# Cross-attention block: cleared rows by GpSimd, x and context laid out by partition, key slots copied in four parts

## The chip, the cores and the metric

The kernel runs on one core of one Trainium2 chip. The metric is the device time of one launch in microseconds (us). Arrays are rearranged on the host before the launch, which isn't part of the time.

## The reference

A cross-attention block with an MLP, for 16 batches of 256 query tokens and 64 context tokens, width 128, 16 heads of 8, hidden size 512, all in float32:

```python
xq = layer_norm(x, qn_w, qn_b)
ctx = layer_norm(context, cn_w, cn_b)
q = (xq @ q_w).reshape(B, N, H, D)
kv = (ctx @ kv_w).reshape(B, M, 2, H, D)
k, v = (kv[:, :, 0], kv[:, :, 1])
attn = jnp.einsum('bnhd,bmhd->bhnm', q, k) * scale
attn = jnp.where(xa_mask[:, None, :, :], neg, attn)
attn = jax.nn.softmax(attn, axis=-1)
out = jnp.einsum('bhnm,bmhd->bnhd', attn, v).reshape(B, N, C) @ proj_w + proj_b
x = x + out
h = layer_norm(x, n2_w, n2_b)
return x + jax.nn.gelu(h @ fc1_w + fc1_b, approximate=False) @ fc2_w + fc2_b
```

## The kernel before

The program is written out by engine, with every semaphore by hand. Everything stays in SBUF: x is `xs`, 32 tiles of 128 tokens x 128 channels, context is `cs`, 8 such tiles.

**Loads.** SyncE (SP) issues, in order: a small identity (L250), context (L251), x tiles 0 to 7 (L252), vectors and identity (L253, L254, semaphore `ld_v`), the masks twice (L255, L256), the first 512 weight columns (L257, `ld_w`), x tiles 8 to 15 (L258), the MLP weights (L259, `ld_f`), x tiles 16 to 31 (L260). In the arrays x and context, a token's row of 512 bytes is contiguous and the rows of one partition are not neighbours. GpSimd issues four more loads (L336 to L339).

**Head.** VectorE takes statistics of context and of x tiles 0 to 7, forms folded weights and normalised context (`cn`, L697), ScalarE and TensorE make the keys, and `khl` holds each key as a high part (L463, `k_hi`) and a low part (L723, `k_split`), in two halves of 512 columns (8 batches each). `key_slots(n)` (L269) has SP copy half n of `khl` into `ks`, SBUF to SBUF, four DMAs of 256 KB: each puts the 128 rows of a part into one group of 32 partitions. `ks_loaded[n]` counts them.

**Per batch.** `slots(b, turn)` has SP wait for `qhi_done`, issue qm <- qhl (L278), two qs <- qhl, wait for `qlo_done` and issue two more qs (L282); five DMAs of 128 KB. There are four buffers `qm` and `qs`. `qm[turn]` has 128 rows: 0 to 31 are the query, 64 to 127 the mask (256 KB, `copy_mask`, L207, by SP for batches 0 to 3, by ScalarE's queue from 4 on), and 32 to 63 zeros, apart from the row maxima that L500 later writes to 16 of them. GpSimd spreads keys of a batch into `km` (L355) and `kbd` (L363).

TensorE's loop has `scores_for_max` three batches ahead in part, `scores`, `numerator` and `denominator` one behind, `project` two behind. `scores_for_max(b, 0)` is where it waits for batch b's keys (`km_done`) and for `qm_loaded[turn]`, which counts the DMAs into that `qm`. In `step(1)`, the call with b = 3 comes behind two `scores` calls of batch 1 and ahead of everything else; in `step(2)` the same holds for b = 4.

**The order on SP's queue** once the loads are issued: wait for `zero_km` (VectorE's zeroing of `km`), zero rows of `qm` 0 and 1 (`zero_place`, L289, 128 KB each, 32 rows of 4 KB), wait for the mask and `copy_mask` 0 and 1, `key_slots(0)`, `zero_place` 2 and 3, `slots` 0 and 1, `copy_mask` 2 and 3, `slots(2)`, `key_slots(1)`, `slots(3)`, then a loop of `slots` for 4 to 15, then the stores of the result. GpSimd's queue: its four loads, then w1 (L343) once `ld_f` and `ld_v` are there, then it waits for `ks_loaded[0]` before `km` of batch 0.

The last third of the time is the MLP (`mlp`, chunks of four tiles), which the change doesn't touch.

Of the kernel before, what the change touches and what calls it, by code (L numbers as in the profile page):

```python
# [28 lines left out]
F32 = mybir.dt.float32  # L29
# [5 lines left out]
P = 128  # L35
B, N, M, C = 16, 256, 64, 128
# [10 lines left out]
NT = B * TB  # L47
NC = B * M // P
XC = (0, 8, 16, NT)
NPAIR = H // 2  # L50

RX, RM = R, R + 2 * H
# [13 lines left out]
def xattn_block(nc, x, ctx_in, mask, mask_t, weights, vecs, rows, ident_in, hsel_in, vsel_in,  # L66
                rsel_in, ident_m_in, out):
    stack = ExitStack()
    with stack:
        def sb(name, shape, dt):  # L70
            return stack.enter_context(nc.sbuf_tensor(name, shape, dt))

        def sem(name):
            return stack.enter_context(nc.semaphore(name))
# [12 lines left out]
        xs = sb("xs", [P, NT, C], F32)  # L87
# [12 lines left out]
        cs = sb("cs", [P, NC, C], F32)  # L100
# [32 lines left out]
        qm = [sb(f"qm{p}", [P, G, N], F32R) for p in range(4)]  # L133
        km = [sb(f"km{p}", [P, G, HG, M], F32R) for p in range(2)]
# [20 lines left out]
        ld_w, ld_f, ld_v, ld_c, ld_k, ld_t, ld_m = (  # L155
            sem("ld_w"), sem("ld_f"), sem("ld_v"), sem("ld_c"), sem("ld_k"), sem("ld_t"), sem("ld_m"))
        ld_x = [sem(f"ld_x{n}") for n in range(3)]
# [5 lines left out]
            sem("var_ready"), sem("lnv_done"), sem("seed_ready"), sem("scales_ready"))  # L163
        cn_ready, ct_tr, ct_ready, ct_twice, k_mm, k_hi, k_split = (
            sem("cn_ready"), sem("ct_tr"), sem("ct_ready"), sem("ct_twice"), sem("k_mm"), sem("k_hi"), sem("k_split"))
        ks_loaded = [sem(f"ks_loaded{n}") for n in range(2)]
        v_mm, v_ready, mask_ready, pb_ready = sem("v_mm"), sem("v_ready"), sem("mask_ready"), sem("pb_ready")
        w1_done, w1_hi, w1_split = sem("w1_done"), sem("w1_hi"), sem("w1_split")
        xn_done, xt_tr, xt_done, q_mm, qhi_done, qlo_done = (
# [1 line left out]
        qs_loaded = [sem(f"qs_loaded{p}") for p in range(4)]  # L171
        qm_loaded = [sem(f"qm_loaded{p}") for p in range(4)]
        ld_i, ident_spread = sem("ld_i"), sem("ident_spread")
        zero_rsel, zero_km, ones_set = sem("zero_rsel"), sem("zero_km"), sem("ones_set")
        km_done, kbd_done, vbd_done, xb_done = sem("km_done"), sem("kbd_done"), sem("vbd_done"), sem("xb_done")
        s_mm, s_red, mct_tr, mct_done = sem("s_mm"), sem("s_red"), sem("mct_tr"), sem("mct_done")
        t_mm, exp_done, od_mm, rden_done, on_done, pj_mm, x1_done, st2_done = (
# [22 lines left out]
        def value(eng, v):  # L200

            return v if isinstance(v, int) else eng.snap(v)
# [25 lines left out]

        def copied_for_max(b, turn):

            return 8 * (b - turn) + 48


        def chunk_steps(eng, step, first=0):
# [9 lines left out]
        @block.sync  # L244
        def _(sp):

            for par in range(2):
                sp.sem_inc(yo_free[par], 16)
            xv = x.rearrange("b (t p) c -> p (b t) c", p=P)
            sp.dma_start(ident_m[RM:P, :], ident_m_in).then_inc(ld_i, 16)  # L250
            sp.dma_start(cs[:, :, :], ctx_in.rearrange("(u e) m c -> (e m) u c", e=2)).then_inc(ld_c, 16)  # L251
            sp.dma_start(xs[:, 0:XC[1], :], xv[:, 0:XC[1], :]).then_inc(ld_x[0], 16)  # L252
            sp.dma_start(vec[:, :], vecs).then_inc(ld_v, 16)  # L253
            sp.dma_start(ident[:, :], ident_in).then_inc(ld_v, 16)  # L254
            sp.dma_start(mkw[:, :, :], mask).then_inc(ld_k, 16)  # L255
            sp.dma_start(mktw[:, :], mask_t).then_inc(ld_t, 16)  # L256
            sp.dma_start(w[:, 0:W1], weights[:, 0:W1]).then_inc(ld_w, 16)  # L257
            sp.dma_start(xs[:, XC[1]:XC[2], :], xv[:, XC[1]:XC[2], :]).then_inc(ld_x[1], 16)  # L258
            sp.dma_start(w[:, W1:WCOLS], weights[:, W1:WCOLS]).then_inc(ld_f, 16)  # L259
            sp.dma_start(xs[:, XC[2]:XC[3], :], xv[:, XC[2]:XC[3], :]).then_inc(ld_x[2], 16)  # L260

            def key_slots(n):


                cols = slice(512 * n, 512 * n + 512)
                for part, done in enumerate((k_hi, k_split)):
                    sp.wait_ge(done, n + 1)
                    for s in (part, part + 2):
                        sp.dma_start(ks[R * s:R * s + R, :, cols].bitcast(F32), khl[:, part, cols].bitcast(F32))\  # L269
                          .then_inc(ks_loaded[n], 16)  # L270

            def slots(b, turn):


                for part, done in enumerate((qhi_done, qlo_done)):
                    sp.wait_ge(done, b + 1)
                    if part == 0:
                        sp.dma_start(qm[turn][0:R, :, :].bitcast(F32), qhl[turn % 2][:, 0, :].bitcast(F32))\  # L278
                          .then_inc(qm_loaded[turn], 16)
                    for s in range(2):  # L280
                        at = R * (2 * part + s)
                        sp.dma_start(qs[turn][at:at + R, :, :].bitcast(F32), qhl[turn % 2][:, part, :].bitcast(F32))\  # L282
                          .then_inc(qs_loaded[turn], 16)


            sp.wait_ge(zero_km, 2)

            def zero_place(turn):
                sp.dma_start(qm[turn][RX:RM, :, :].rearrange("p g n -> p (g n)").bitcast(F32),  # L289
                             km[0][RX:RM, :, :, :].rearrange("p g h m -> p (g h m)").bitcast(F32))\  # L290
                  .then_inc(qm_loaded[turn], 16)

            for b in range(2):
                zero_place(b)
            sp.wait_ge(mask_ready, 1)
            for b in range(2):
                copy_mask(sp, b, b)
            key_slots(0)
            for b in range(2, 4):
                zero_place(b)  # L300
            for b in range(2):
                slots(b, b)
            for b in range(2, 4):
                copy_mask(sp, b, b)
            slots(2, 2)
            key_slots(1)
            slots(3, 3)
            with sp.Fori(0, B // 4 - 1) as t:
                for e in range(4):
                    slots(4 * t + e + 4, e)  # L310

            ov = out.rearrange("b (t p) c -> p (b t) c", p=P)

            def store(j, par):
                first, ready = value(sp, CH * j), value(sp, j + 1)
                sp.wait_ge(y_done, ready)
                sp.dma_start(ov[:, ds(first, CH), :], yo[par][:, :, :]).then_inc(yo_free[par], 16)

            with sp.Fori(0, NCH // 2 - 1) as t:
                store(2 * t, 0)  # L320
                store(2 * t + 1, 1)
            store(NCH - 2, 0)

            for half in range(2):
                sp.wait_ge(y_done, NCH + half)
                t = CH // 2 * half
                sp.dma_start(ov[:, NT - CH + t:NT - CH + t + CH // 2, :], yo[1][:, t:t + CH // 2, :])\
                  .then_inc(yo_free[1], 16)

            sp.wait_ge(yo_free[0], 16 * (NCH // 2) + 16)  # L330
            sp.wait_ge(yo_free[1], 16 * (NCH // 2) + 32)
# [3 lines left out]
        def _(pool):  # L335
# [2 lines left out]
            pool.dma_start(vsel[:, :, :], vsel_in).then_inc(ld_m, 16)  # L338
            pool.dma_start(rsel[RX:RM, :, :], rsel_in.bitcast(F32R)).then_inc(ld_m, 16)  # L339

            pool.wait_ge(ld_f, 16)
            pool.wait_ge(ld_v, 32)
            nc.gpsimd.tensor_tensor(w1[:, :], w[:, W1:W1 + HID], vec[:, 4:5].to_broadcast([P, HID]), ALU.mult)\  # L343
# [3 lines left out]
            def project_bias(b):  # L347

                nc.gpsimd.tensor_tensor(
                    x1[:, ds(TB * b, TB), :], xs[:, ds(TB * b, TB), :],  # L350
                    pb[:, :].unsqueeze(1).to_broadcast([P, TB, C]), ALU.add).then_inc(xb_done, 1)
# [17 lines left out]
            def prepare(b, par):  # L369

                pool.wait_ge(t_mm, 4 * (b - 1))
                if not isinstance(b, int) or b + 1 < B:
                    k_for_max(b + 1, 1 - par)
                k_slots(b, par)

            def prepare_v(b, par):

                wait(pool, od_mm, b - 1)
                nc.gpsimd.tensor_tensor(
                    vbd[par][:, :, :, :],  # L380
                    vraw[:, ds(b, 1), :].rearrange("p o (q r) -> p (o q) r", q=G).unsqueeze(2)
                    .to_broadcast([P, G, 2, R]),
                    vsel[:, :, :].unsqueeze(1).to_broadcast([P, G, 2, R]), ALU.mult).then_inc(vbd_done, 1)
# [18 lines left out]
            prepare(2, 0)  # L402
            prepare_v(1, 1)
            project_bias(1)
            pool.wait_ge(ks_loaded[1], 64)
            with pool.Fori(0, (B - 4) // 2) as t:
                prepare(2 * t + 3, 1)
                prepare_v(2 * t + 2, 0)
                project_bias(2 * t + 2)
                prepare(2 * t + 4, 0)  # L410
                prepare_v(2 * t + 3, 1)
                project_bias(2 * t + 3)
            prepare(B - 1, 1)
            prepare_v(B - 2, 0)
            project_bias(B - 2)
# [474 lines left out]
        def _(pe):  # L890
# [132 lines left out]
            pe.wait_ge(k_split, 2)  # L1023
            pe.wait_ge(ident_spread, 1)
            pe.wait_ge(zero_km, 2)
            pe.wait_ge(zero_rsel, 1)
            for k in range(4):
                scores_for_max(0, k, 0)
# [156 lines left out]
    return ident, hsel, vsel, rsel, np.eye(M, dtype=np.float32)  # L1185


def by_slot_row(w):


    return w.reshape(C, G, R).transpose(0, 2, 1).reshape(C, C)
# [30 lines left out]
```

## Time and profile before

| | |
|---|---|
| median of 3 runs | 217.16 us (215.64 to 218.31) |
| the profiled execution, its own time | 215.99 us |
| its span, first to last instruction | 214.2 us |
| TensorE busy | 176.4 us (82%) |
| VectorE, ScalarE, GpSimd busy | 129.9, 120.7, 98.1 us |
| DMA, mean rate | 112 GB/s, 23.93 MB |

The span is 1.8 us shorter than the profiled execution's time. Busy shares are means over three stages that differ: a head of some 32 us in which TensorE has little to do, the attention loop to about 140 us, the MLP to the end. In a row of the trace, SPq and ACTq are the queues on which SyncE and ScalarE issue DMAs, PE is TensorE, POOL is GpSimd, DVE is VectorE, ACT is ScalarE. L892 is TensorE's helper `mm`.

### The profile page before, as it was taken

To read this page: it belongs to the slowest core of one execution; us is meant where nothing else is said; L and a number is where in the kernel's file an instruction comes from. 1 tells how busy PE (TensorE), PEld (TensorE's weight loads), DVE (VectorE), ACT (ScalarE), POOL (GpSimd) and SP (SyncE) were. 2 spreads that over 40 slices of the span, in tenths; PEclk is the share of its full clock that TensorE was granted. 3 is DMA by queue.
4 is the path that set the end of the run, shared out by engine and by line. 5 is a ranking of instruction groups with operands and counts; after the bars stand their busy time and mean duration, and the time that the engine had idled before them with its cause. 6 is when DMAs were issued, how large, how long until landed. Compare 5 with 4: busy or idle time off the path is not lost.

```text
span 214.2 us, 4526 instructions
## 1 busy us (share of the span) xinstructions
PE 176.4 (82%) x1500; PEld 146.6 (68%) x1500; DVE 129.9 (61%) x350; ACT 120.7 (56%) x245; POOL 98.1 (46%) x82
## 2 busy tenths in 40 slices
PE   0045819890699999999997898989989999999984
PEld 0033409890677778887776766866669889998884
DVE  4489836695356788677777766866768722432111
ACT  6135431773177778777776574673589753355400
POOL 5002039674098777789775785832004221022200
PEclk9999999998599999999999999999999999999999
DMA  4999998399847667875665752500000110111102
GB/s 115 233 338 233 226 213 183 94 141 125 133 121 158 132 145 140 171 166 135 125 131 132 171 122 63 117 0 0 5 0 0 52 50 8 41 49 52 49 21 77
DMA packets 26224, 23.93 MB, mean 112 GB/s; under 512 B 2320, under 2 KB 23952, under 8 KB 26208
## 3 DMA queue, kind: packets, MB, share of 16 engines
q1 hardware_dynamic: 22784, 20.28, 41.9%
q10 hardware_dynamic: 3264, 3.15, 8.0%
q0 software_dynamic: 160, 0.30, 0.9%
q8 instruction: 9, 0.15, 0.3%
q14 instruction: 7, 0.06, 0.1%
HBM read 4.32 MB, written 2.10 MB: 30 GB/s over the span
## 4 chain that ended last, share of the span: by engine, by line
PE 73%; DVE 8%; DMA 8%; issue 6%; ACT 3%; SPq 1%; POOL 1%; DVEq 0%; ACTq 0%; POOLq 0%
PE bank L892 68%; DMA ks<-khl 4%; DMA ident<-in_ident 4%; PE bank L925 2%; PE bank L951 2%; PE bank L1094 2%; DVE cn L697 1%; POOL km L355 1%; DVE stats L667 1%; DVE x L745 1%; ACT L602 1%; ACT pt L611 1%; DVE stats L762 0%; ACT xn L470 0%; DVE on L756 0%
## 5 line engine op out<-in xcount | busy, mean ns | idle before, releaser
L355 POOL TENSOR_TENSOR km<-ks,hsel 32x1024 fp32r<-32x1024 f32 x16 | 30.1, 1885 | 38.5 <-PE bank L892 25.9
L737 DVE TENSOR_REDUCE mc<-bank 128x8 f32<-128x512 f32 x64 | 40.8, 682 | 11.2 <-PE bank L892 11.2
L892 PE MATMUL bank<-km,qm 128*128 128x256 f32 x128 | 28.8, 335 | 14.7 <-issue 10.1
L552 ACT ACTIVATE pt<-bank 128x512 f32<-128x512 f32 x64 | 36.7, 597 | 5.9 <-PE bank L892 5.5
L892 PE MATMUL bank<-qs,kbd 128*128 128x256 f32 x128 | 34.7, 299 | 1.5 <-ACT vraw L532 0.6
L892 PE MATMUL bank<-qm,rsel 128*128 128x256 f32 x128 | 32.7, 283 | 0.0
L611 ACT ACTIVATE pt<-bank,b 128x512 f32<-128x512 f32 x32 | 21.8, 690 | 19.3 <-PE bank L892 19.2
L892 PEld LDWEIGHTS bank<-km,qm 128*128 128x128 f32 x128 | 20.4, 204 | 17.2 <-issue 16.2
L424 POOL TENSOR_TENSOR cs<-x,row 128x512 f32<-128x512 f32 x8 | 10.3, 1290 | 45.1 <-DVE cn L843 31.7
L892 PEld LDWEIGHTS bank<-w,pt 128*128 128x128 f32 x256 | 29.7, 192 | 1.6 <-issue 1.0
L892 PE MATMUL bank<-w,pt 128*128 128x128 f32 x256 | 29.9, 275 | 0.9 <-DVE cn L843 0.9
L363 POOL TENSOR_TENSOR kbd<-ks,hsel 128x1024 fp32r<-128x1024 f32 x16 | 30.2, 1886 | 1.0 <-PE bank L892 1.0
L892 PE MATMUL bank<-qs,w1hl 128*128 128x512 f32 x96 | 26.3, 409 | 0.8 <-DVE qs L835 0.8
L892 PEld LDWEIGHTS bank<-qs,kbd 128*128 128x128 f32 x128 | 24.6, 193 | 2.8 <-ACT vraw L532 0.8
L892 PEld LDWEIGHTS bank<-qm,rsel 128*128 128x128 f32 x128 | 24.6, 192 | 0.0
L892 PEld LDWEIGHTS bank<-qs,w1hl 128*128 128x128 f32 x96 | 16.8, 189 | 4.3 <-DVE qs L835 1.0
L745 DVE TENSOR_TENSOR x<-x,bank 128x256 f32 (+1 forms) x16 | 6.7, 421 | 17.7 <-PE bank L892 17.7
L892 PE MATMUL bank<-pt,vbd 128*32 128x256 f32 x256 | 17.1, 385 | 0.4 <-DVE on L756 0.4
L843 DVE TENSOR_TENSOR cn<-bank,cs 128x512 f32<-128x512 f32 x7 | 4.8, 692 | 20.5 <-PE bank L892 20.5
L892 PE MATMUL bank<-pt,vsel 128*32 128x256 f32 x256 | 16.8, 379 | 0.0
L470 ACT ACTIVATE xn<-xs,shift,rstd 128x128 f32<-128x128 f32 (+1 forms) x32 | 14.1, 494 | 3.4 <-DVE shift L662 2.7
L494 ACT ACTIVATE lnd<-bank 128x256 f32<-128x256 f32 x16 | 6.1, 384 | 16.4 <-PE bank L892 14.4
(92 smaller groups left out, 273.6 us busy)
## 6 DMA issues: line engine op xcount, KB each, us to landing
qs<-qhl SPq DMA_DIRECT2D x64, 128.0 KB, 3.9
qm<-maskt ACTq DMA_DIRECT2D x12, 256.0 KB, 3.9
ks<-khl SPq DMA_DIRECT2D x8, 256.0 KB, 6.9
qm<-qhl SPq DMA_DIRECT2D x16, 128.0 KB, 2.8
out<-cn SPq DMA_DIRECT2D x7, 256.0 KB, 2.3
xs<-in_x SPq DMA_DIRECT2D x2, 512.0 KB, 8.1
qm<-maskt SPq DMA_DIRECT2D x4, 256.0 KB, 6.3
cs<-in_ctx SPq DMA_DIRECT2D x1, 512.0 KB, 5.6
```

The costliest lines, as they stand in the source:

```text
L355: nc.gpsimd.tensor_tensor(km[par][0:R, :, :, :], ks[0:R, :, ds(M * b, M)].bitcast(F32).unsqueeze(2).to_broadcast([R, G, HG, M]), hsel[0:R, ...
L363: nc.gpsimd.tensor_tensor(kbd[par][:, :, :, :], ks[:, :, ds(M * b, M)].bitcast(F32).unsqueeze(2).to_broadcast([P, G, HG, M]), hsel[:, :].u ...
L424: nc.gpsimd.tensor_tensor(x1b[par][:, :, :], x1[:, ds(CH * j, CH), :], row[:, 1:2, :].to_broadcast([P, CH, C]), ALU.add).then_inc(x1b_done, 1)
L470: last = nc.scalar.activation(xn[par][:, t, :], xs[:, ds(TB * b + t, 1), :].squeeze(1), ACT.Identity, bias=shift[:, ds(NC + TB * b + t, 1) ...
L494: nc.scalar.activation(lnd[:, :], nd[:, N:2 * N], ACT.Ln).then_inc(ln_done, 1)
L552: nc.scalar.activation(pt[par][:, 2 * k:2 * k + 2, :], t_bank[k % 2][:, :].rearrange("p (j n) -> p j n", j=2), ACT.Exp, scale=SCALE).then_ ...
L611: nc.scalar.activation(gl[par][:, k, :], s_bank[k][:, :], ACT.Gelu, bias=b1[:, k:k + 1])\
L737: nc.vector.tensor_reduce(mc[par][:, t, RX + 8 * half:RX + 8 * half + 8], s_bank[k][:, :].rearrange("p (h m) -> p h m", m=M), AX.X, ALU.ma ...
L745: nc.vector.tensor_tensor(x1[:, ds(TB * b, TB), :], x1[:, ds(TB * b, TB), :], pj[:, 0:N].rearrange("p (t c) -> p t c", t=TB), ALU.subtract ...
L843: nc.vector.tensor_tensor(yo[par][:, :, :], t_bank[par][:, :].rearrange("p (t c) -> p t c", t=CH), x1b[par][:, :, :], ALU.add).then_inc(y_ ...
L892: return nc.tensor.matmul(o, lhsT, rhs, start=start, stop=stop, **kw)
L925: last = nc.tensor.transpose(misc[:, P * t:P * t + P], xn[par][:, t, :], ident[:, :])
```

## The change

- The DMAs `zero_place` are gone, and with them SP's wait for `zero_km`. GpSimd clears rows 32 to 63 of the four `qm` with memsets, behind its four loads; it waits for them itself, and TensorE waits for `zero_qm` once, ahead of the first `scores_for_max`. `copied_for_max` counts 32 in place of 48.
- x and context are rearranged on the host so that each partition's rows are neighbours: a load of 8 tiles is 4 KB contiguous a partition.
- `key_slots` copies 256 columns (4 batches), in four parts of four DMAs of 128 KB: part 0 where half 0 was, part 1 where half 1 was (behind `slots(2)`), parts 2 and 3 behind `slots(3)`, ahead of `slots(4)`. GpSimd waits for part 1 where it waited for half 1, and for parts 2 and 3 ahead of its loop, which begins four batches later (two calls of `two` stand ahead of it).

```diff
         def copied_for_max(b, turn):
 
-            return 8 * (b - turn) + 48
+            return 8 * (b - turn) + 32
...
-            xv = x.rearrange("b (t p) c -> p (b t) c", p=P)
             sp.dma_start(ident_m[RM:P, :], ident_m_in).then_inc(ld_i, 16)
-            sp.dma_start(cs[:, :, :], ctx_in.rearrange("(u e) m c -> (e m) u c", e=2)).then_inc(ld_c, 16)
-            sp.dma_start(xs[:, 0:XC[1], :], xv[:, 0:XC[1], :]).then_inc(ld_x[0], 16)
+            sp.dma_start(cs[:, :, :], ctx_in).then_inc(ld_c, 16)
+            sp.dma_start(xs[:, 0:XC[1], :], x[:, 0:XC[1], :]).then_inc(ld_x[0], 16)
...
             def key_slots(n):
-                cols = slice(512 * n, 512 * n + 512)
+                cols = slice(256 * n, 256 * n + 256)
                 for part, done in enumerate((k_hi, k_split)):
-                    sp.wait_ge(done, n + 1)
+                    sp.wait_ge(done, n // 2 + 1)
...
-            sp.wait_ge(zero_km, 2)
-
-            def zero_place(turn):
-                sp.dma_start(qm[turn][RX:RM, :, :].rearrange("p g n -> p (g n)").bitcast(F32),
-                             km[0][RX:RM, :, :, :].rearrange("p g h m -> p (g h m)").bitcast(F32))\
-                  .then_inc(qm_loaded[turn], 16)
-
-            for b in range(2):
-                zero_place(b)
...
             key_slots(0)
-            for b in range(2, 4):
-                zero_place(b)
...
             slots(2, 2)
             key_slots(1)
             slots(3, 3)
+            key_slots(2)
+            key_slots(3)
...
+            for turn in range(4):
+                nc.gpsimd.memset(qm[turn][RX:RM, :, :].rearrange("p g n -> p (g n)").bitcast(F32), 0.0)\
+                    .then_inc(zero_qm, 1)
+
+            pool.wait_ge(zero_qm, 4)
             pool.wait_ge(ld_f, 16)
...
             pool.wait_ge(ks_loaded[1], 64)
-            with pool.Fori(0, (B - 4) // 2) as t:
...
+            two(2)
+            two(4)
+            pool.wait_ge(ks_loaded[2], 64)
+            pool.wait_ge(ks_loaded[3], 64)
+            with pool.Fori(0, (B - 8) // 2) as t:
+                two(2 * t + 6)
...
             pe.wait_ge(zero_km, 2)
+            pe.wait_ge(zero_qm, 4)
...
+def by_partition(rows, tiles):
+
+    return rows.reshape(tiles, P, C).transpose(1, 0, 2)
```

## Rows read from the trace of the kernel before

**Rows 1.** The span and the granted TensorE clock of the core.

```profile
core 0: 214.2 us, clock 0.984
```

**Rows 2.** The chain that ended last, in order: start us, us, what.

```profile
3.45 7.84 DMA ident<-in_ident
...
20.57 0.67 DVE khl L723
...
21.85 8.24 DMA ks<-khl
...
32.37 3.75 PE bank L892 x16
...
48.34 7.18 issue
55.52 2.05 PE bank L892 x8
```

**Rows 3.** Windows: stretch, busy of each engine (count), clock, DMA share, GB/s.

```profile
4.00:10.00 6.00, 0.00 (x0) 0.00 (x0) 2.46 (x15) 2.10 (x4) 0.21 (x1) 1.00 1.06 249
11.00:15.00 4.00, 1.54 (x7) 1.58 (x8) 3.54 (x18) 1.91 (x1) 0.00 (x0) 1.00 1.11 346
24.80:27.30 2.50, 2.03 (x7) 1.15 (x5) 2.34 (x10) 1.07 (x2) 0.00 (x0) 1.00 1.09 205
45.50:53.00 7.50, 2.84 (x23) 2.55 (x22) 5.85 (x12) 3.87 (x10) 5.10 (x4) 0.92 1.07 124
53.00:57.50 4.50, 1.98 (x9) 2.01 (x10) 1.10 (x2) 0.00 (x0) 0.00 (x0) 0.50 1.11 172
70.00:110.00 40.00, 40.00 (x419) 32.88 (x422) 30.74 (x71) 30.78 (x72) 31.76 (x26) 1.00 0.69 145
```

**Rows 4.** SP's DMA issues in order of time: start us, us, line, what, count.

```profile
10.46 6.39 SPq L289 DMA_DIRECT2D qm<-km  x2
16.89 1.41 SPq L207 DMA_DIRECT2D qm<-maskt  x2
...
22.50 1.25 SPq L289 DMA_DIRECT2D qm<-km  x2
...
42.41 2.55 SPq L269 DMA_DIRECT2D ks<-khl  x4
46.49 0.55 SPq L278 DMA_DIRECT2D qm<-qhl  x1
47.08 2.81 SPq L282 DMA_DIRECT2D qs<-qhl  x4
59.98 0.56 SPq L278 DMA_DIRECT2D qm<-qhl  x1
```

**Rows 5.** Single DMAs of SP from issue (6.6, 44.4, 46.5, 60.0 us) to landing, us last.

```profile
w<-in_weights SPq DMA_DIRECT2D x1, 256.0 KB, 6.8
...
ks<-khl SPq DMA_DIRECT2D x1, 256.0 KB, 10.3
...
qm<-qhl SPq DMA_DIRECT2D x1, 128.0 KB, 8.9
...
qm<-qhl SPq DMA_DIRECT2D x1, 128.0 KB, 2.8
```

**Rows 6.** The page's DMA issues: median us to landing of all 64.

```profile
qs<-qhl SPq DMA_DIRECT2D x64, 128.0 KB, 3.9
```

**Rows 7.** Lines L697, L355, L675 and L343: duration ns min/median/max, first and last start.

```profile
L697 DVE TENSOR_SCALAR cn<-cs,mean,rstd x8: 332/342/1061, 12.3 to 17.8; 128x128 f32<-128x128 f32 x8
...
L355 POOL TENSOR_TENSOR km<-ks,hsel x16: 1883/1885/1887, 30.2 to 131.7; 32x1024 fp32r<-32x1024 f32 x16
...
L675 DVE TENSOR_SCALAR km<-ones x2: 676/679/682, 1.1 to 1.7; 32x1024 fp32r<-32x1024 f32 x2
...
L343 POOL TENSOR_TENSOR w<-w,vec x1: 1135/1135/1135, 16.4 to 16.4; 128x512 f32<-128x512 f32 x1
```

**Rows 8.** The timeline of TensorE, ScalarE at the stall, and in a later step.

```profile
55.52 1.19 PE L892 MATMUL bank<-km,qm 128*128 128x256 f32 x4 [7.18 <-issue]
...
59.63 1.07 PE L892 MATMUL bank<-pt,vbd 128*32 128x256 f32 x16
...
62.85 0.73 PE L892 MATMUL bank<-km,qm 128*128 128x256 f32 x4
...
106.95 0.73 PE L892 MATMUL bank<-km,qm 128*128 128x256 f32 x4
...
109.64 0.40 ACT L485 ACTIVATE qhl<-bank 128x256 fp32r<-128x256 f32 x1
109.71 1.07 PE L892 MATMUL bank<-pt,vbd 128*32 128x256 f32 x16
```

More of the change, by code:

```diff
@@ L165, in xattn_block @@
             sem("cn_ready"), sem("ct_tr"), sem("ct_ready"), sem("ct_twice"), sem("k_mm"), sem("k_hi"), sem("k_split"))
-        ks_loaded = [sem(f"ks_loaded{n}") for n in range(2)]
+        ks_loaded = [sem(f"ks_loaded{n}") for n in range(4)]
         v_mm, v_ready, mask_ready, pb_ready = sem("v_mm"), sem("v_ready"), sem("mask_ready"), sem("pb_ready")
@@ L173, in xattn_block @@
         ld_i, ident_spread = sem("ld_i"), sem("ident_spread")
-        zero_rsel, zero_km, ones_set = sem("zero_rsel"), sem("zero_km"), sem("ones_set")
+        zero_rsel, zero_km, zero_qm, ones_set = sem("zero_rsel"), sem("zero_km"), sem("zero_qm"), sem("ones_set")
         km_done, kbd_done, vbd_done, xb_done = sem("km_done"), sem("kbd_done"), sem("vbd_done"), sem("xb_done")
@@ L257, in _ @@
             sp.dma_start(w[:, 0:W1], weights[:, 0:W1]).then_inc(ld_w, 16)
-            sp.dma_start(xs[:, XC[1]:XC[2], :], xv[:, XC[1]:XC[2], :]).then_inc(ld_x[1], 16)
+            sp.dma_start(xs[:, XC[1]:XC[2], :], x[:, XC[1]:XC[2], :]).then_inc(ld_x[1], 16)
             sp.dma_start(w[:, W1:WCOLS], weights[:, W1:WCOLS]).then_inc(ld_f, 16)
-            sp.dma_start(xs[:, XC[2]:XC[3], :], xv[:, XC[2]:XC[3], :]).then_inc(ld_x[2], 16)
+            sp.dma_start(xs[:, XC[2]:XC[3], :], x[:, XC[2]:XC[3], :]).then_inc(ld_x[2], 16)
             def key_slots(n):
-                cols = slice(512 * n, 512 * n + 512)
+                cols = slice(256 * n, 256 * n + 256)
                 for part, done in enumerate((k_hi, k_split)):
-                    sp.wait_ge(done, n + 1)
+                    sp.wait_ge(done, n // 2 + 1)
                     for s in (part, part + 2):
@@ L404, in _, with two @@
             project_bias(1)
-            pool.wait_ge(ks_loaded[1], 64)
-            with pool.Fori(0, (B - 4) // 2) as t:
[L407 to L412, printed above, removed]
+            def two(first):
+                prepare(first + 1, 1)
+                prepare_v(first, 0)
+                project_bias(first)
+                prepare(first + 2, 0)
+                prepare_v(first + 1, 1)
+                project_bias(first + 1)
+            pool.wait_ge(ks_loaded[1], 64)
+            two(2)
[4 more added lines that the diff above has]
+                two(2 * t + 6)
             prepare(B - 1, 1)
@@ L1209 @@
     ident, hsel, vsel, rsel, ident_m = constants()
-    arrays = {"x": a["x"], "ctx": a["ctx_1024"], "mask": mask, "mask_t": mask_t, "weights": weights, "vecs": vecs, "rows": rows,
+    arrays = {"x": by_partition(a["x"], NT), "ctx": by_partition(a["ctx_1024"], NC), "mask": mask, "mask_t": mask_t, "weights": weights, "vecs": vecs, "rows": rows,
               "ident": ident, "hsel": hsel, "vsel": vsel, "rsel": rsel,
```

## The prediction

> **What bounds the kernel now.** I read the profile in this order: span and clock, the chain of work that ended last, SP's own DMA issues, and then the rates of the DMA engines in the stretches where that chain passes through a DMA. The span is 214.2 us [rows 1], the execution's own time 1.8 us more. From 70 to 110 us TensorE is busy all 40 of 40 us [rows 3], and the MLP isn't touched, so whatever the change does must happen ahead of the steady loop. There the chain has two holes [rows 2]. One is the head: TensorE's first scores start at 32.37, and the chain before them is a load (identity, landed at 11.29), ten microseconds of VectorE up to the low key part at 21.24, a key copy issued at 21.85 that lands 8.24 later at 30.09, and `km` on GpSimd (1.89 [rows 7]). The other is 7.18 us of "issue" at 48.34, ended at 55.52 by the first `scores_for_max` of batch 3 [rows 2, 8]. That TensorE waits there for `qm` of turn 3 follows from SP's queue: its query copy is issued at 46.49 [rows 4] and takes 8.9 us to land, at 55.4, where the same copy in the loop takes 2.8 [rows 5]. Ahead of it stands 1 MB of key copies, issued 42.41 to 44.96 [rows 4], the last of them 10.3 us in flight [rows 5]. So both holes are data ahead in the DMA queues, and the DMA share is 1.05 to 1.11 in each [rows 3].
>
> **Loads of x and context.** In 4 to 10 us, where context and x tiles 0 to 7 are in flight in pieces of 512 bytes, the engines are full (1.06) and move 249 GB/s; in 11 to 15, where masks and weights go in rows of 2 KB with x tiles 8 to 15 partly behind, 346 [rows 3]. Ahead of the identity stand 1.05 MB of context and x and GpSimd's 0.29 MB. The stretch 4 to 10 moved 1.49 MB; at 346 that takes 4.3 us in place of 6.0, a gain of 1.7, and if only the 1.4 MB ahead counted (less the 0.18 moved by 4.0) the identity would land near 7.6, a gain of 3.7. The first weights, which VectorE needs at 13.4 (issue 6.6 plus 6.8 [rows 5]), are behind the same data. VectorE's work from 11.3 to 21.24 has no gap to speak of, so it moves as a block. I take 2.5 us; the bounds are 0 and 3.7. `k_split` is then at 18.8.
>
> **The memsets.** Four memsets of 32x1024 on GpSimd aren't in the trace. Below is VectorE's zeroing of the same shape, 0.68 us; above is a two-input GpSimd operation on it, 1.89 [rows 7]. I take 1.0: GpSimd is free at 4.2, so they end at 8.3 (at most 11.8), under the wait for `ld_f`, whose w1 product starts at 16.4 [rows 7] and will hardly start before 12. They cost nothing by themselves; without that cover they would be still 10 us ahead of the first `km`. They may slow VectorE: one of the eight `cn` operations took 1.061 us for 0.342 while the w1 product ran [rows 7], 0.7 lost. I leave that at nothing here, as VectorE is idle until context lands, and keep 0.7 in the range.
>
> The Trainium skill says on its page SBUF — State Buffer ("Who interferes with whom") that VectorE in its two-port mode and GpSimd block each other for a whole instruction. The long `cn` row agrees. By that rule the head would gain 1.8 where I take 2.5, if a memset met a tensor_scalar of the critical chain.
>
> **SP without the zero copies.** Four DMAs go. The first two were issued over 6.39 us, since the first blocked; the other two took 1.25 of SP between `key_slots(0)` and `slots(0)` [rows 4]. SP's time there isn't on the path, as the mask copies at 16.89 and the keys at 19.6 had to wait for their engines anyway, or nearly. What counts is 256 KB of zeros ahead of or among the first keys: at 205 GB/s [rows 3], 1.3 us.
>
> **Key part 0.** It is 512 KB where 1 MB was: 2.5 us less at 205 [rows 3]. With the zeros gone and x tiles 16 to 31 landed by about 17 and the masks (512 KB, 2.6 us at 205) by about 20, the last key copy, issued at 21.85 - 2.5 = 19.35, meets almost no backlog. Four copies of 128 KB in a row are what `slots` does, median 3.9 to landing [rows 6]. So it lands at 23.3, not 30.09: 6.8 us earlier. Lower bound: without any faster load, 30.09 - 1.3 - 2.5 = 26.3, 3.8 earlier. Upper bound: 22.3. `km` of batch 0, and TensorE's first scores, come at 32.37 - 6.8 = 25.6. The other conditions are ready: `k_split` 2 (26.8 before, 24.3 now), `qm` of batch 0 (query copy issued 24.03 - 2.5 = 21.5, plus 2.8). From there GpSimd, VectorE and TensorE keep their order, and all shifts by 6.8: the query of batch 3 is ready for SP at 46.49 - 6.8 = 39.7, TensorE wants `qm` at 48.34 - 6.8 = 41.5.
>
> **Key part 1 ahead of `slots(3)`.** 512 KB for 1 MB. `slots(2)` is issued at 32.4 to 35.5, the part to 38.1. At 205 GB/s it is through before 39.7 and `qm` lands at 39.7 + 2.8 = 42.5. The second key half however moved at 124 GB/s (45.5 to 53 us, engines full at 1.07), then it was 172, and nothing in the profile tells why it is slower than the first half [rows 3]. At 124 the part takes 4.2 us, from about 37 to 41.2, and `qm` lands near 43.8. I take 43.0: a stall of 1.5 us in place of 7.18. TensorE resumes 55.52 - 43.0 = 12.5 us earlier than before.
>
> **Clock.** In the stall the granted clock fell to its lower level, 0.50 in 53 to 57.5 [rows 3]. From the resumed scores to the numerator of that step TensorE took 59.63 - 55.52 = 4.11 us; in a later step 109.71 - 106.95 = 2.76 [rows 8]. A short stall leaves the clock at 2.4 GHz, 1.35 us. So TensorE wants `qm` of batch 4 at 43.0 + (62.85 - 55.52) - 1.35 = 49.0.
>
> **Key parts 2 and 3 ahead of `slots(4)`.** This is what is late next. SP is busy with `slots(3)` for 3.4 us (39.7 to 43.1) and then with eight key copies at 0.64 each, 5.1 us, to 48.2 [rows 4]. The query of batch 4 is ready 109.64 + 0.40 - 106.95 = 3.1 us after its step's scores [rows 8], at 46.1; its copy now waits for SP to 48.2 and lands at 51.0 at the earliest. Ahead of it in the queues from about 41 are `slots(3)` 0.64 MB, the mask of batch 4 0.26 and the parts 1.02, 1.92 MB: 9.4 us at 205, so 50.4, plus 0.6 for its own data: 51 to 51.5. At 124 it is 15.5 us: 57. With 124 for the keys alone and 205 for the rest, 8.3 + 4.4 gives 54.3. The pieces are now 1 KB like those of `slots`, which in the loop move 145 GB/s at a share of 0.69, 210 for a full share [rows 3], so I take a value nearer to the fast end, 52.7. A second stall of 3.7 us stands where none was. Batch 4's scores come at 62.85 before: the gain is 10.1 us. GpSimd needs parts 2 and 3 only for batch 8, six steps later, so its new waits cost nothing. After `slots(4)` the loop runs as before, its few short stalls with it.
>
> **Sum.** 6.8 (head to first scores) + 5.7 (stall 7.18 to 1.5) + 1.35 (clock) - 3.7 (new stall) = 10.1 us. 215.99 - 10.1 = 205.9 for an execution such as the profiled one; the median of the runs stands 1.2 above it, 217.16 - 10.1 = 207.1. I forecast 207.0.
>
> **Rivals.**
> - *512-byte pieces cost nothing* (chance 0.10). The 249 GB/s of the first stretch would be start-up, not piece size; for it, the first microseconds are included, against it, the share there is 1.06. Then the first scores gain 3.8, not 6.8, and all later times with them: 7.1 us, 210.0. The Trainium skill, DMA: Bandwidth & Descriptors ("Specifications"), gives 512 bytes as enough for line rate, which would be this case.
> - *Key parts slow throughout* (0.12). 124 GB/s for all 1.92 MB: `qm` of batch 4 at 57, the gain 5.9, less 1.35 as the clock falls in the 8 us stall: 4.5, 212.7. For it, the 7.5 us at that rate; against it, the first half at 205.
> - *Slots(4) held by SP alone* (0.13). Data is through, 51.0, 11.8 us: 205.3. The best case with a faster load (3.7) is 204.1.
> - *Slower than before* (0.03). The one way is the place of parts 2 and 3: 1.92 MB ahead of batch 4's query. From 41 to 62.2 that needs under 90 GB/s to lose everything, and 75 for 2% (4.3 us more). No full stretch shows less than 124, so this is nearly excluded.
>
> **How the numbers follow.** The forecast has 0.60 and its own range is 205.3 to 209.5; the rest (0.02) is what I haven't seen. The range reaches from 203.8 (fast load and fast keys, with a run a little under the median) to 211.5, between the two slower rivals' times. A difference within 2% (212.8 to 221.5) is about what can't be told from no change. Faster by more than that: forecast, the SP and the 512-byte rival and over half of the slow keys: 0.92. Within 2%: 0.06. Slower: 0.02.
>
> **What would show it.** Identity landed by 9.5 and weights by 11.5 (loads); four GpSimd rows near 1.0 us from 4.2; first scores at 25 to 26; the stall ahead of batch 3's scores under 2.5 us with clock 1.00 throughout; a new one of 2 to 6 us ahead of batch 4's; the loop period unchanged. I am wrong if the identity still lands at 11, if key copies run at 124 again, or if a stall lasts past batch 4.

## The result, and the profile after

| | before | after |
|---|---|---|
| median of 4 runs | 217.74 us (215.64 to 219.59) | 213.67 us (212.4 to 214.34) |
| ratio to before, 95% interval | | 0.988 (0.9837 to 0.9923) |
| the profiled execution: its time, its span | 215.99, 214.2 us | 213.05, 211.2 us |

The change gives 1.2%, some 3 us where 10.1 were forecast, and the median lies outside the stated range (203.8 to 211.5). The ratio compares fast executions alone, and so gives less than the 4.1 us between the two medians; the spans of the profiled executions differ by 3.0. First the chain that ended last, in order (start us, us, what), the rows that answer to [rows 2]:

```profile
3.13 7.42 DMA ident<-in_ident
...
35.73 1.14 issue
...
41.74 4.32 issue
46.06 2.05 PE bank L895 x8
...
51.11 6.91 DMA qm<-qhl
...
66.20 1.00 PE bank L895 x8
```

The 7.18 us hole ahead of batch 3's scores is now 4.32. A hole of 1.14 has come ahead of batch 2's, and behind batch 3's stands a query copy 6.91 us in flight. The same in TensorE's timeline, which gives the first scores too (to be held against [rows 8]):

```profile
26.64 1.18 PE L895 MATMUL bank<-km,qm 128*128 128x256 f32 x8 [0.20 <-POOL km L350]
...
36.87 0.71 PE L895 MATMUL bank<-km,qm 128*128 128x256 f32 x4 [1.14 <-issue]
...
46.06 1.19 PE L895 MATMUL bank<-km,qm 128*128 128x256 f32 x4 [4.32 <-issue]
...
58.15 0.73 PE L895 MATMUL bank<-km,qm 128*128 128x256 f32 x4 [3.39 <-DMA qm<-qhl]
```

Read as gains over before: first scores 32.37 to 26.64, 5.7 us; batch 3's scores 55.52 to 46.06, 9.5; batch 4's 62.85 to 58.15, 4.7; and batch 5's (69.36 on the chain of before) 66.20, 3.2. From there the loop has the same period, and the span ends 3.0 us earlier. So nearly all of the 10 us was there at 46 us, where the forecast had 12.5, and two thirds of it was gone by 66. The windows (stretch, busy of the engines and counts, clock, DMA share, GB/s) say with what, beside [rows 3]:

```profile
4.00:10.00 6.00, 0.00 (x0) 0.00 (x0) 2.63 (x15) 2.36 (x5) 3.85 (x5) 1.00 0.99 253
11.00:15.00 4.00, 2.34 (x10) 2.10 (x10) 3.86 (x22) 1.91 (x1) 0.00 (x0) 1.00 1.06 421
27.00:58.00 31.00, 21.60 (x163) 18.74 (x162) 20.50 (x48) 17.28 (x39) 19.62 (x15) 0.89 1.13 164
46.00:52.00 6.00, 5.94 (x32) 5.11 (x36) 2.86 (x5) 2.58 (x7) 2.04 (x2) 0.50 1.15 161
...
59.00:62.00 3.00, 3.00 (x15) 2.87 (x13) 1.66 (x3) 1.43 (x3) 0.51 (x1) 0.50 0.35 59
```

From 27 to 58 us the DMA queues are full without a pause (share 1.13) and move 164 GB/s, not the 205 that the forecast took. The clock is at its lower level (1.2 GHz, 0.50) in 46 to 52 behind the 4.3 us hole, and again in 59 to 62 behind the next. SP's issues, beside [rows 4]:

```profile
35.58 2.54 SPq L268 DMA_DIRECT2D ks<-khl  x4
39.89 0.55 SPq L277 DMA_DIRECT2D qm<-qhl  x1
40.48 3.32 SPq L281 DMA_DIRECT2D qs<-qhl  x4
43.85 5.66 SPq L268 DMA_DIRECT2D ks<-khl  x8
51.11 0.55 SPq L277 DMA_DIRECT2D qm<-qhl  x1
```

and their single DMAs from issue (5.6, 21.2, 39.9, 51.1 us) to landing, beside [rows 5]:

```profile
w<-in_weights SPq DMA_DIRECT2D x1, 256.0 KB, 6.9
...
ks<-khl SPq DMA_DIRECT2D x1, 128.0 KB, 3.1
...
qm<-qhl SPq DMA_DIRECT2D x1, 128.0 KB, 6.1
...
qm<-qhl SPq DMA_DIRECT2D x1, 128.0 KB, 6.9
```

The last key copy of part 0 lands at 24.4 (30.09 before); the query copies of batch 3 and batch 4 take 6.1 and 6.9 us behind key parts 1 and 2, 3.

### The profile page after: what moved, and what is told of

Its sections match the earlier page's. It is cut to its first block, busy times and chain, and to the rows that moved or that the text cites. A ratio compares the mean times of both kernels' runs of the same rounds, so it can differ in the third digit from the quotient of the medians.

```text
span 211.2 us, 4511 instructions
## 1 busy us (share of the span) xinstructions
PE 176.4 (84%) x1500; PEld 145.7 (69%) x1500; DVE 130.4 (62%) x350; ACT 121.2 (57%) x245; POOL 101.3 (48%) x86
## 3 DMA queue, kind: packets, MB, share of 16 engines
HBM read 4.32 MB, written 2.10 MB: 30 GB/s over the span
## 4 chain that ended last, share of the span: by engine, by line
PE 73%; DVE 8%; DMA 7%; issue 5%; ACT 5%; SPq 1%; DVEq 0%; ACTq 0%
PE bank L895 69%; DMA ident<-in_ident 4%; DMA qm<-qhl 3%; PE bank L928 2%; PE bank L1098 2%; PE bank L954 1%; DVE cn L700 1%; ACT xn L473 1%; DVE stats L670 1%; DVE x L748 1%; ACT L605 1%; ACT pt L614 1%; DVE sa L644 0%; ACT ct L460 0%; DVE stats L765 0%
## 5 line engine op out<-in xcount | busy, mean ns | idle before, releaser
L895 PE MATMUL bank<-qs,kbd 128*128 128x256 f32 x128 | 35.3, 303 | 1.5 <-ACT vraw L535 0.6
L895 PE MATMUL bank<-qm,rsel 128*128 128x256 f32 x128 | 33.5, 288 | 0.0
L895 PEld LDWEIGHTS bank<-w,pt 128*128 128x128 f32 x256 | 29.7, 192 | 1.6 <-issue 1.0
L895 PEld LDWEIGHTS bank<-qs,kbd 128*128 128x128 f32 x128 | 25.1, 196 | 2.8 <-ACT vraw L535 0.8
L895 PEld LDWEIGHTS bank<-qm,rsel 128*128 128x128 f32 x128 | 25.2, 197 | 0.0
L895 PE MATMUL bank<-pt,vbd 128*32 128x256 f32 x256 | 17.6, 393 | 0.4 <-DVE on L759 0.4
```

The lines of the kernel that those rows point to most:

```text
L895: return nc.tensor.matmul(o, lhsT, rhs, start=start, stop=stop, **kw)
```

## The experiments

**Each part alone.** With x and context by partition and nothing else:

```diff
-            sp.dma_start(xs[:, 0:XC[1], :], xv[:, 0:XC[1], :]).then_inc(ld_x[0], 16)
+            sp.dma_start(xs[:, 0:XC[1], :], x[:, 0:XC[1], :]).then_inc(ld_x[0], 16)
```

> The kernel before with x and context laid out by partition and nothing else. Theory (the head of the changed kernel is still ended by the DMA queues, and what is gained ahead of the first scores passes through): the identity lands near 10.6 us (11.3 before), the last x load near 18.5 (21.6 before), the first key half, behind zeros and masks, 2 to 3 us earlier than 30.1, the first scores at 29 to 30.5, the stall ahead of batch 3's scores still near 7 us; 213.5 to 215.5 us. Rival (the layout gave the whole gain of the head, first scores at 26.6 as in the changed kernel): 211 to 212.5 us. Rival (512-byte pieces cost nothing): first scores at 32.4 and no change.

Measured: 0.9936 (0.9881 to 0.9991), and the span is 212.3 us. The identity lands at 10.4, the last x load at 18.5, the last copy of the first key half at 27.2, the first scores come at 29.5 and the hole ahead of batch 3 is 7.19 us: the theory's picture, and neither rival's. What ends the wait ahead of the first scores is here no longer a key copy but batch 0's query copy, 6.1 us in flight behind keys and zeros.

With the memsets alone:

```diff
-            for b in range(2):
-                zero_place(b)
...
+                nc.gpsimd.memset(qm[turn][RX:RM, :, :].rearrange("p g n -> p (g n)").bitcast(F32), 0.0)\
+                    .then_inc(zero_qm, 1)
```

> The kernel before with the zero rows cleared by GpSimd and nothing else. Theory: 256 KB less ahead of the first key half, at 160 to 205 GB/s 1.3 to 1.6 us earlier first scores, and the rest passes through: 215.5 to 216.5 us. Rival (SP's blocked issue of 6.4 us was itself on the path): 3 us or more. Rival (memsets slow VectorE's head by over 1 us): no gain.

Measured: 0.997 (0.9932 to 1.0009), not told apart from no change. The last copy of the first key half lands at 28.1, 2.0 us earlier than before, and the hole ahead of batch 3 is 7.18.

With the four parts alone, in the same places of SP's queue:

```diff
-                cols = slice(512 * n, 512 * n + 512)
+                cols = slice(256 * n, 256 * n + 256)
...
             slots(2, 2)
             key_slots(1)
             slots(3, 3)
+            key_slots(2)
+            key_slots(3)
```

> The kernel before with the four key parts and nothing else. Theory: first scores 2.5 to 3.5 us earlier, the stall ahead of batch 3 shorter than 7.2 us but a new one of 3 to 7 us ahead of batch 4, with the lower clock behind both; the sum near nothing, 215 to 218.5 us. Rival (the parts are what made the changed kernel faster): 213 to 214 us.

Measured: 0.9942 (0.9895 to 0.9989). The hole ahead of batch 3 is 2.94 us, and batch 4's query copy, issued at 52.6, takes 6.89 us. The new wait is the parts' own doing and needs neither of the other edits. Median 214.73 us: between the theory's 215 and the rival's 214.

**Parts 2 and 3 later.** In the changed kernel part 2 goes behind the slots of batch 4, part 3 behind those of batch 5:

```diff
             slots(3, 3)
-            key_slots(2)
-            key_slots(3)
+            slots(4, 0)
+            key_slots(2)
+            slots(5, 1)
+            key_slots(3)
```

> The changed kernel, with key part 2 behind the slots of batch 4 and part 3 behind those of batch 5, in place of both ahead of batch 4. Theory (a): the 1 MB ahead of batch 4's query copy is what takes the gain back: that copy lands within 3 to 4 us of its issue, near 54 to 55 us in place of 58.0, the granted clock doesn't fall a second time, 208 to 210.5 us. Theory (b): the queues are full to about 60 us whatever the order, so the wait only moves to the copies of batch 5 or 6, and the time stays at 212 to 214 us.

Measured: 0.9887 (0.9801 to 0.9972), as the changed kernel. Batch 4's copy now lands 2.8 us after its issue, at 54.1, as (a) said, but without the time that (a) hung on it. The chain of this kernel shows where the wait went, to the copies of batches 5 and 6:

```profile
57.64 5.79 DMA qm<-qhl
...
66.79 4.74 DMA qm<-qhl
```

(b) holds for the time: eight key copies in a row ahead of batch 4, or four ahead of batches 5 and 6 each, cost those batches a wait.

**Halves again, and no parts 2 and 3 at all.** Two edits bound the question. In the first, the changed kernel gets its key copies in two halves back (layout and memsets remain):

```diff
-                cols = slice(256 * n, 256 * n + 256)
+                cols = slice(512 * n, 512 * n + 512)
```

> The changed kernel with the keys in two halves again, so layout and memsets alone. Theory (each part gives a little, and the four parts move the wait from batch 3 to batch 4 without shortening it): first scores near 27 to 28 us (first half 1 MB), stall ahead of batch 3 near 7 us, none ahead of batch 4; 213 to 215 us. Rival (the four parts lose): at or under 212 us. Rival (the parts carry the gain): 215 us or more.

Measured: 0.9998 (0.9959 to 1.0037). I had expected about 0.99, the layout and the memsets together; they give nothing, which is where the rival had it (the parts carry the gain). The windows of 23 to 27 us of this kernel,

```profile
23.00:27.00 4.00, 3.01 (x8) 1.28 (x6) 3.52 (x15) 2.54 (x7) 0.00 (x0) 1.00 1.05 126
```

of memsets alone,

```profile
23.00:27.00 4.00, 3.52 (x10) 1.92 (x8) 3.38 (x13) 2.22 (x5) 0.00 (x0) 1.00 1.02 224
```

and of the layout alone

```profile
23.00:27.00 4.00, 3.53 (x8) 1.49 (x6) 3.50 (x15) 2.07 (x5) 0.00 (x0) 1.00 1.05 217
```

show a part of the reason: all three move the first key half with full queues, two of them at some 220 GB/s and the one with both edits at 126. Its last key copy takes 8.1 us and lands at 29.2, later than with either edit alone (28.1 and 27.2). When SP issues batch 5's query copy, layout_only is 2.3 us ahead of the kernel before, memset_only 1.9 and this kernel 0.9. That fits slower copies that took back 1.0 to 1.4 us of what the loads or the zeros had given. The other 0.9 isn't explained by them; in the profiled execution a wait of 1.27 us for a query copy at 88.8, which neither of the other two has, takes more than that.

In the second, the copies are left out:

```diff
             slots(3, 3)
-            key_slots(2)
-            key_slots(3)
...
-                    ks[0:R, :, ds(M * b, M)].bitcast(F32).unsqueeze(2).to_broadcast([R, G, HG, M]),
+                    ks[0:R, :, ds(M * (b % 8), M)].bitcast(F32).unsqueeze(2).to_broadcast([R, G, HG, M]),
```

> The changed kernel without the copies of key parts 2 and 3: batches 8 to 15 use the keys of batches 0 to 7, so the output differs, at the same work on every engine. It gives the whole price of these eight copies. Theory (the queues are full, each 128 KB costs 0.9 us in them, eight cost 7 us, of which the wait ahead of batch 4 and the clock behind it are 6 to 7): batch 4's copy lands 3 us after issue, the second fall of the clock is gone, 206 to 208.5 us. Rival (another wait, on SP or GpSimd, stands behind this one): 210 us or more.

Measured: 0.9562 (0.9505 to 0.962), 207.0 us. That this is the figure forecast for the whole change is a coincidence: the forecast had a hole of 3.7 us ahead of batch 4 in it, and here there is none. Batch 4's copy lands 2.8 us after its issue. From batch 3 on, one scores row has a wait, and then none up to 105 us:

```profile
46.06 0.71 PE L891 MATMUL bank<-km,qm 128*128 128x256 f32 x4 [2.88 <-issue]
...
105.10 0.71 PE L891 MATMUL bank<-km,qm 128*128 128x256 f32 x4 [1.00 <-issue]
```

The wait at 105 is none of the key copies' doing: the changed kernel has one of 1.40 at 111.75, the kernel before one of 1.10 at 114.56. The eight copies in their place cost 0.988 less 0.956, 3.2% or some 7 us (6.5 by the spans, 211.2 and 204.7).

**Parts 2 and 3 spread.** All copies are made, one at a time:

```diff
             slots(3, 3)
-            key_slots(2)
-            key_slots(3)
...
+            later = [(n, s) for n in (2, 3) for s in (0, 2, 1, 3)]
+            for b in range(4, B):
+                slots(b, b % 4)
+                if later:
+                    key_copy(*later.pop(0))
```

> The changed kernel with the eight copies of key parts 2 and 3 issued one at a time, each behind the slots of one batch from 4 on; GpSimd waits for part 2 ahead of batch 7's preparation and for part 3 ahead of batch 11's. In the loop a batch takes 6.29 us and its six copies some 5 us of the queues, so 1.2 us is free, and one key copy takes 0.9. Theory: the queues have room once a period and no wait is left behind batch 3's, 206 to 208.5 us, as without the copies. Rival (what is free is less, since the copies and the mask interleave): stalls of up to 1 us in eight periods, 209 to 213 us.

Measured: 0.9589 (0.9539 to 0.9638), 207.95 us. The same bytes, 2.9% faster than the changed kernel and not told apart from leaving them out. Its scores rows with a wait from 35 to 75 us (one more, of 0.75, stands at 80.85):

```profile
36.77 0.71 PE L903 MATMUL bank<-km,qm 128*128 128x256 f32 x4 [0.61 <-issue]
45.93 1.20 PE L903 MATMUL bank<-km,qm 128*128 128x256 f32 x4 [4.30 <-issue]
60.86 0.73 PE L903 MATMUL bank<-km,qm 128*128 128x256 f32 x4 [0.48 <-DMA qm<-qhl]
```

With the variant fine_timed, below, it is the fastest kernel that moves all the bytes, and it beats both the kernel before and the changed one. Two of these kernels also write a loop out that the changed kernel keeps as a loop (GpSimd's in both, SP's in this one). That isn't the gain: from batch 5's query copy to batch 15's it takes no_parts_2_3 66.4 us, the kernel before 66.5, the changed kernel 66.8 and parts_spread 68.3. The gain is all ahead of batch 5's copy, issued at 62.8 in the changed kernel and at 56.6 and 57.0 in these two.

**Part 1 divided too.** Of part 1 only the copy into rows 0 to 31 stays ahead of batch 3's slots:

```diff
             slots(2, 2)
-            key_slots(1)
+            later = [(1, 2), (1, 1), (1, 3)] + [(n, s) for n in (2, 3) for s in (0, 2, 1, 3)]
+            key_copy(1, 0)
             slots(3, 3)
...
+            key_copy(*later.pop(0))
+            key_copy(*later.pop(0))
...
+            pool.wait_ge(ks_first, 16)
```

> The changed kernel with the key copies spread as in parts_spread, and part 1 divided too: its copy into rows 0 to 31 (all that km of batch 4 needs) stays behind slots 2, two of the others go behind slots 3, the fourth behind slots 4, then one a batch. Theory (each 128 KB copy taken from ahead of batch 3's query copy takes 0.9 to 1.6 us off its wait, in sum some 4 us): the stall ahead of batch 3 falls from 4.3 to under 1.5 us, the clock doesn't fall, 203.5 to 205.5 us. Rival (the wait goes on to batches 4 to 6, as with two parts late): 206 to 208 us.

Measured: 1.0288 (1.0215 to 1.0362), 221.11 us: slower by 2 to 4%. The hole ahead of batch 3 is gone as expected (0.97), but my list of later copies ended too late. The chain of this kernel at 78 us and GpSimd's wait for the keys:

```profile
78.31 4.09 DMA ks<-khl
82.40 0.07 issue
82.46 1.89 POOL km L359
```

GpSimd stood at `ks_loaded[2]` ahead of `km` of batch 8, and again at part 3's for batch 12 (6.44 us). A transfer put too far back is on the path again. With the later copies issued earlier (two behind batch 4, one behind 5, two behind 6, one each to 10):

```diff
+            later = {3: [(1, 2), (1, 1)], 4: [(1, 3), (2, 0)], 5: [(2, 2)], 6: [(2, 1), (2, 3)],
+                     7: [(3, 0)], 8: [(3, 2)], 9: [(3, 1)], 10: [(3, 3)]}
```

> As parts_fine, with the copies of parts 2 and 3 issued early enough: two behind the slots of batch 4, one behind 5, two behind 6, one each behind 7 to 10. In parts_fine TensorE resumed batch 3's scores some 3 us after its query copy's issue, the clock stayed at 1.00 to 78 us, and then it waited for km of batches 8 and 12, since the last copy of a part was issued too late. Theory (what held the changed kernel back is the place of the key copies in the full queues, all of it): no wait for keys left, no stall over 2 us ahead of batches 3 and 4, 203.5 to 206 us. Rival (with two copies in a period the queues overflow and stalls of 1 to 2 us come back at batches 5 and 7): 206 to 208.5 us.

Measured: 0.9646 (0.9573 to 0.9719), 206.94 us, the same as parts_spread within the intervals. Both waits for keys are gone and the hole ahead of batch 3 is 0.89 us, yet of the 3.4 us taken off it at most 1.0 shows in the medians (206.94 and 207.95). The time is the rival's, but not its stalls of 1 to 2 us: the one left there, ahead of batch 7, is 0.37 us. The chain of this kernel behind batch 3's scores:

```profile
41.37 1.77 DVE sq L670
...
43.16 0.67 DVE rstd L671
...
43.86 0.66 DVE rstd L680
...
44.97 0.49 ACT xn L490
```

The scales of x tiles 8 to 31 are three operations of some 0.18 us that take 1.77, 0.67 and 0.66 while GpSimd works, and TensorE waits 1.90 us for batch 4's normalised x that hang on them. The clock falls to 0.50 in 48 to 50 us all the same, and one query copy at 68.2 takes 3.5 us. SP issues batch 5's query copy 1.4 us earlier than in parts_spread (55.6 and 57.0), so 2.0 of the 3.4 us are gone by then. That the next bounds stand so close behind fits these rows; no run takes VectorE's wait away, so its share isn't shown.

**Why the copies are slow.** The first key half moved at 205 GB/s and the second at 124 before [rows 3]. Several explanations were tried, and none holds. Three of the kernels (parts_contiguous, two_queues, skewed_engines) have one execution each, and the kernel before alone spreads over some 4 us, so only their landings are read, not their times. The stride of the key copies, taken away by storing each part in one 4 KB piece per partition:

```diff
-        ks = sb("ks", [P, G, B * M], F32R)
+        ks = sb("ks", [P, 4, G, 4 * M], F32R)
```

> The changed kernel with ks laid out so that each key copy writes 4 KB in one piece per partition, as the query copies do, in place of four pieces of 1 KB at a stride of 4 KB. Rival on the rate (the stride makes the key copies slow, 0.93 to 1.58 us apart for part 1, where the query copies are 0.8 apart): part 1's four copies land 0.8 us apart, the stall ahead of batch 3 shrinks from 4.3 to some 2.5 us. Theory (copies into the partitions 64 to 127 queue behind each other whatever their stride): spacing of part 1 unchanged, 212 to 214 us.

Measured, one execution: 211.2 us. Part 1's four copies land 0.9, 1.4, 0.8 and 1.7 us apart (0.9, 1.0, 1.6, 1.6 in the changed kernel), the hole ahead of batch 3 is 3.81. A little at most comes from the stride.

The layout taken away (memsets and parts):

> The changed kernel with the old layout of x and context (memsets and four parts alone). What the traces so far show: 32-row copies run in a fast way (some 150 ns for a packet of 2 KB, 1.2 us for a 256 KB key copy, 0.65 for 128 KB) behind zero copies or 512-byte loads, and in a slow way (280 ns, 2.0 us, 0.8 us) where neither is there. Theory M (the layout, without the zero copies, turns the first copies to the slow way and so gives back its gain): here 23 to 33 us runs the fast way, the slots of batches 0 and 1 land 0.6 to 0.7 us apart, the time is no worse than the changed kernel's, 211.5 to 214 us, though the identity lands 0.7 us later. Rival (the slow way comes with a deep queue, whatever came before): 0.8 us apart and 214 to 215.5 us.

Measured: 0.9945 (0.9906 to 0.9984). The slots of batches 0 and 1 land 0.8 us apart, the slow way, though the old layout is back: Theory M falls. The time is the rival's, but not its deep queue: the DMA share of 23 to 27 us is 0.54. The zero copies instead of the memsets (layout and parts):

> The changed kernel with the zero copies by DMA again (layout and four parts alone). Theory M: the zero copies keep the fast way, first scores within 1 us of the changed kernel's 26.6 although 512 KB more are in the queues by 29 us, and the time is 212 to 214.5 us, the second stall ahead of batch 4 as before. Rival (the zero copies cost their bytes, 3 us of full queues): 215 to 216.5 us.

Measured: 0.9825 (0.977 to 0.988). No slower than the changed kernel, so the 512 KB of zero copies that GpSimd took over were worth nothing beside the other two edits. The kept profile is of the longest of the ten executions (216.43 us) and proves little; in it the first scores come at 29.2, not within 1 us of 26.6 as Theory M had it. With this run all eight combinations of the three edits are measured, and the memsets gain nothing clear in any: 0.997 alone, 0.9998 for 0.9936 beside the layout, 0.9945 for 0.9942 beside the parts, 0.988 for 0.9825 beside both.

Two copies at a time, one of them on ScalarE's queue, where SP leaves it out:

```diff
+                if n == 0:
+                    act.wait_ge(k_hi, 1)
+                    act.dma_start(ks[2 * R:3 * R, :, 0:512].bitcast(F32), khl[:, 0, 0:512].bitcast(F32))\
+                        .then_inc(ks_loaded[0], 16)
```

> The two halves (layout and memsets, no parts) with one of the four copies of the first key half, the one into partitions 64 to 95, issued on ScalarE's queue beside SP's copy into partitions 0 to 31. It tests why the slow way is slow. Theory P (in the slow way all 16 engines work on the same 32-row copy and share half of the ways into SBUF; two copies into different partitions at the same time use both): the two first copies land together some 2.4 us after the second's start, where one after the other took 4.1 us. Rival (the reading of khl or the engines themselves are the limit): 4 us for both, as before.

Measured, one execution: 215.89 us. Both are issued at 18.66 and land at 23.3 and 25.4, 2.1 us apart as before; 23 to 27 us moves 128 GB/s. Theory P falls. And one copy of 8 rows ahead of them, to put the engines out of step:

```diff
+            for n in range(3):
+                sp.wait_ge(ld_x[n], 16)
+            sp.dma_start(x1[0:8, :, :], xs[0:8, :, :]).then_inc(skewed, 16)
             key_slots(0)
```

> The two halves again (two_halves), with one copy of 8 rows of 16 KB issued just ahead of the first key half, which keeps some of the DMA engines busy 0.6 us longer than the others (xs to x1, where it is written over later). Theory S (key copies of 256 KB land 2.05 us apart where the engines take up a copy in step, and 1.2 us apart where they are out of step, as behind zero copies or 512-byte loads): the first half's copies land 1.1 to 1.4 us apart, the last of them near 26 us in place of 29.2. Rival (something else decides): 2.0 us apart, first scores 0.6 us later than in two_halves.

Measured, one execution: 218.05 us; the copies land at 25.4, 27.4, 29.4 and 32.2, 2.0 us and more apart. Theory S falls too, as far as one such copy tests it. That the same 32-row copies run in stretches of some 220 or some 125 GB/s is shown; the cause stays open.

## Why the prediction was wrong, step by step

- **What bounds the kernel**: right. Both holes were data ahead in the queues: with less of it ahead, the first scores came 5.7 us earlier (6.8 forecast) and the 7.18 us hole shrank to 4.32.
- **Loads**: mis-sized. 2.5 us was taken for the identity's landing and `k_split`; they moved 0.7 and 0.6. Later loads ran faster than I assumed, 421 GB/s in 11 to 15 us, but 4 to 10 us moved 253 where it had been 249. Over all kernels that stretch moved 236 to 253 GB/s with the new layout (two_halves and the changed kernel are the ends) and 237 to 264 without it (parts_only and memset_parts). So its low rate isn't the piece size, as the 512-byte rival said. The rest of that rival was wrong: the loads themselves landed earlier, context at 5.4 us for 7.1, x tiles 0 to 7 at 9.0 for 10.2, the last x load at 18.5 for 21.6. The Trainium skill's 512 bytes for line rate (DMA: Bandwidth & Descriptors, "Specifications") agrees with the first stretch; the rise in 11 to 15 us, 346 to 419 GB/s in layout_only by the layout alone, speaks against it, though masks and weights share that window.
- **Memsets**: the size was right. The row of L332 (duration ns min/median/max):

```profile
L332 POOL MEMSET qm<- x4: 943/943/944, 4.3 to 6.9; 32x1024 f32 x4
```

  They end at 7.9, under the wait for weights, and cost nothing. But the zero copies cost nothing either that shows in the time (layout_parts). What they free at the start is lost later: memset_parts has its first scores at 27.7 where parts_only has them at 29.7, and batch 3's at 46.8 for 47.5. GpSimd stood in VectorE's way all the same, not by a memset but by the w1 product, which moved with its weights onto another operation of the chain. The timeline of the changed kernel:

```profile
15.21 1.04 POOL L338 TENSOR_TENSOR w<-w,vec 128x512 f32<-128x512 f32 x1 [7.33 <-DMA w<-in_weights]
15.25 1.03 DVE L644 TENSOR_SCALAR sa<-sa 128x8 f32<-128x8 f32 x1
```

  In the kernel before the same operation (its L641, 128x8 float32) took 0.17 us, and the product met a `cn` operation in its place, 0.7 lost [rows 7]; in the changed kernel no `cn` takes over 0.35. So 0.86 us is lost where 0.72 was, and the change in it is 0.14, not the whole. What the Trainium skill says of the shared pair (SBUF — State Buffer, "Who interferes with whom"), the whole instruction blocked, agrees with this row.
- **Key part 0**: right in its mechanism, 24.4 for 23.3. Issued 1.9 us later than forecast, it then took 3.1 us where I took 3.95.
- **Key part 1 ahead of `slots(3)`**: the step that failed first, in the term "5.7 (stall 7.18 to 1.5)", which measured 2.9. SP issued batch 3's query copy at 39.9 (39.7 forecast), but it landed at 46.0 for 43.0, since the queues were full from 27 us on at 164 GB/s and not through by 39.7. The 205 GB/s came from one stretch of the fast sort; `slots` copies are here 0.8 us apart for 128 KB. The same full queues gave batch 2 its 1.14 us. 27 to 58 moved 31 us x 164 GB/s, 5.1 MB; at 205 it would have been 24.8 us, an estimate of 6.2 us less, near to what is missing. No run has the same order of copies at a higher rate, so this share of the rate is worked out and not shown; what the runs show is the price of the place of parts 2 and 3.
- **Clock**: failed with it. The stall was 4.3 us, not 1.5; behind it the granted clock was 0.50 as in the kernel before, so the 1.35 us of the sum were not gained, and it was 0.50 a second time behind the stall ahead of batch 4.
- **Key parts 2 and 3 ahead of `slots(4)`**: the right place for the next wait, wrongly priced. The forecast was a wait that costs 3.7 us with the copy landing at 52.7; it landed at 58.0, and of the lead over the kernel before 4.8 us went by batch 4's scores and 1.5 more by batch 5's, 6.3 for the term of 3.7. The rival of slow keys put it at 57 and the time at 212.7: that was the case nearest to what happened (213.67), and I gave it 0.12. no_parts_2_3 prices the eight copies at some 7 us.
- **Sum**: measured, 5.7 for the 6.8 of the head, 2.9 for the 5.7 of the stall, nothing for the 1.35 of the clock, and 0.9 between head and stall that the sum didn't have (2.0, in which TensorE's first eight scores took 1.18 us where they took 2.05, less the 1.1 ahead of batch 2); then less 4.8 to batch 4 and 1.5 to batch 5 for the 3.7 of the new stall. That gives 3.2, the spans 3.0.

That two kernels come to the forecast's time (207.0 and 207.95 us) once parts 2 and 3 are out of the way of the query copies doesn't bear it out: they do so with a hole of 2.9 or 4.3 us ahead of batch 3 where it had 1.5, and with next to none ahead of batch 4 where it had 3.7.

## What to carry to other kernels

Where DMA queues are full over a long stretch, a transfer made smaller or earlier gains only what the queues become free by; add up the bytes from the first microsecond at which they stay full, at the rate of that very stretch, and then ask which transfer on the path stands behind which that has time. Put transfers with time one by one into the periods that have room (some 0.9 us of copy into some 1.2 us of room here), and no later than their reader: the same eight copies were worth 7 us in their place, and put too late they cost more than they had gained.

## What the runs showed of the hardware that was not expected

- SBUF to SBUF copies into 32 partitions have two speeds in full queues: 256 KB in 1.2 us or in 2.1 us, a stretch at 217 to 224 GB/s or at 126 (23 to 27 us of layout_only and memset_only, and of two_halves); the last of the four key copies takes some 1.8 us in all three. With the keys in halves, each of two edits alone left them fast and both together made them slow. A second queue and a copy ahead for some of the engines did not make them fast, and the stride, tested on copies of 128 KB, made little difference. The cause is open.
- With x and context in pieces of 4 KB and more the loads moved 414 to 425 GB/s in 11 to 15 us, and 345 to 347 in every kernel with pieces of 512 bytes; 4 to 10 us stayed at 236 to 264 with either.
- A VectorE operation on 128x8 numbers that takes 0.17 us took 1.03 beside a GpSimd product of 1.04, and one on 128x24 numbers took 1.77 (fine_timed).
